# A vision-tower kernel on eight cores: token tables by a three-term recurrence, and a delta rule on 32x32 blocks without DRAM round trips

## What was changed

The fine and coarse factors of the table are made by a three-term recurrence: from two start values each, `e[lo + m] = a * e[lo] - b * e[lo - m]` at distances 1, 2 and 4, in 6 pieces of 32 tokens (`params`, `build`); the sines are taken of 11 multiples of the angle for each token. Two evacuations with 0/1 selectors and a 32x32 block transpose (`evac`, `rows_`) bring the rows into the token order of a chunk. The delta rule lies on the partitions as 4 head pairs of 2 x 16; its operands are 32x32 blocks, half zero by a selector (`pair`, `minus`), its layout changes are block transposes on VectorE, and its cumulated decays are products with a constant triangle (`upto`). All DRAM scratch is gone, with GpSimd's tables, expansions and solutions. ScalarE's function tables are loaded by explicit calls, and the orders of all engines are new. The diff, cut:

```diff
--- before.py
+++ after.py
...
+        def dve_order(params, build, rows_, codes, normalise, take_, gates, expand, relate, invert, factors, recur, output,
+                      attend, hidden, down):
+            params(0)
+            build(0)
+            build(1)
+            rows_(0)
+            normalise(0)
+            params(1)
             codes(0)
+            build(2)
+            take_(0)
+            gates(0)
+            expand(0)
             codes(1)
+            relate(0)
+            invert(0)
+            factors(0)
             codes(2)
+            build(3)
+            recur(0, 0)
+            rows_(1)
+            recur(0, 1)
+            normalise(1)
+            recur(0, 2)
+            params(2)
+            recur(0, 3)
+            build(4)
+            output(0)
             codes(3)
+            take_(1)
+            gates(1)
+            attend(0)
+            expand(1)
+            build(5)
+            rows_(2)
+            normalise(2)
             codes(4)
             codes(5)
+            relate(1)
             codes(6)
             codes(7)
+            codes(8)
             invert(1)
+            factors(1)
             hidden(0, 0)
+            recur(1, 0)
             hidden(0, 1)
+            recur(1, 1)
             hidden(0, 2)
+            recur(1, 2)
             hidden(0, 3)
+            recur(1, 3)
             hidden(0, 4)
             hidden(0, 5)
             output(1)
+            take_(2)
+            gates(2)
             expand(2)
+            relate(2)
+            down(0)
             attend(1)
             invert(2)
+            factors(2)
             hidden(1, 0)
+            recur(2, 0)
             hidden(1, 1)
+            recur(2, 1)
             hidden(1, 2)
             recur(2, 2)
             hidden(1, 3)
             recur(2, 3)
             hidden(1, 4)
             hidden(1, 5)
             output(2)
+            down(1)
             attend(2)
+            for j in range(6):
+                hidden(2, j)
             down(2)
...
+        def tiles():
+            for u in range(U):
+                for r in range(HP):
+                    yield u, slice(32 * r, 32 * r + 32)
...
-            def made(c):
-                sp.wait_ge(a_hsb, 2 * c + 2)
-                for g in range(4):
-                    for b in range(B):
-                        src = hsb[32 * g + NA * b:32 * g + NA * b + NA, :].rearrange("a (q l) -> a q l", l=NB)
-                        dst = hd[b, c * TC + g:(c + 1) * TC:4, :].rearrange("q (a l) -> a q l", l=NB)
-                        sp.dma_start(dst, src).then_inc(a_hout, 16)
-                sp.wait_ge(a_hout, 16 * 8 * (c + 1))
-                for b in range(B):
-                    sp.dma_start(htok[b * TC:(b + 1) * TC, c, :], hd[b, c * TC:(c + 1) * TC, :]).then_inc(a_hin, 16)
...
+            def angles(c):
+                ts = slice(c * TC, (c + 1) * TC)
+                ang, trg = (angle[:, h * NK * TC:(h + 1) * NK * TC] for h in range(2))
+                step(dve.tensor_tensor(ang.rearrange("p (k t) -> p k t", t=TC), u1[:, ts].unsqueeze(1).to_broadcast([P, NK, TC]),
+                                       multiple.unsqueeze(2).to_broadcast([P, NK, TC]), ALU.mult))
+                for o, (first, last) in enumerate(((0, 3), (3, 4), (4, 5), (5, NK))):
+                    go(dve.tensor_scalar(trg[:, first * TC:last * TC], ang[:, first * TC:last * TC], offs[:, o:o + 1], ROUND, ALU.add, ALU.add))
+                settle()
+                dve.scalar_tensor_tensor(trg, trg, ROUND, ang, ALU.subtract, ALU.subtract).then_inc(a_ang, 1)
...
+            def params(c):
+                ts = slice(c * TC, (c + 1) * TC)
+                if c:
+                    angles(c)
+                trg = angle[:, NK * TC:].rearrange("p (k t) -> p k t", t=TC)
+                st = begin[:, c % 2]
+                tmp = scr[:, 0:TC]
+                low, high = (scr[:, TC * (1 + 2 * h):TC * (3 + 2 * h)].rearrange("p (b t) -> p b t", b=B) for h in range(2))
+                dve.wait_ge(a_pow, NPOW - 1)
+                dve.wait_ge(a_trig, 4 * (c + 1))
+                if c >= 2:
+                    dve.wait_ge(a_start, 2 * c - 2)
+                go(dve.tensor_tensor(st[:, :, 0, 1], power[:, 0, ts], trg[:, 0], ALU.mult))
+                go(dve.tensor_tensor(tmp, power[:, 0, ts], power[:, 4, ts], ALU.mult))
+                go(dve.tensor_tensor(st[:, :, 1, 0], power[:, 4, ts], trg[:, 1], ALU.mult))
+                go(dve.tensor_tensor(trg[:, 3:5], trg[:, 3:5], power[:, 5, ts].unsqueeze(1).to_broadcast([P, 2, TC]), ALU.mult))
+                for kind in range(2):
+                    go(dve.scalar_tensor_tensor(coef[:, c % 2, 0, :, :, kind], trg[:, 5 + 3 * kind:8 + 3 * kind], 2.0, power[:, 5 * kind:5 * kind + 3, ts], ALU.mult, ALU.mult))
+                settle()
+                go(dve.tensor_tensor(st[:, :, 1, 1], tmp, trg[:, 2], ALU.mult))
+                go(dve.tensor_tensor(low, trg[:, 3].unsqueeze(1).to_broadcast([P, B, TC]), dr[:, ts].rearrange("p t b -> p b t"), ALU.mult))
+                step(dve.tensor_tensor(high, trg[:, 4].unsqueeze(1).to_broadcast([P, B, TC]), di[:, ts].rearrange("p t b -> p b t"), ALU.mult))
+                dve.tensor_tensor(st[:, :, 2:4, 1].rearrange("p t b -> p b t"), low, high, ALU.add).then_inc(a_begin, 1)
+            def build(x):
+                c, half = x // 2, x % 2
+                ts = slice(TP * half, TP * half + TP)
+                dve.wait_ge(a_start, x + 1)
+                dve.wait_ge(a_side, 3 * (c + 1))
+                e = tab[:, x % 2].rearrange("p t (k d) e -> p (t k) d e", k=2)
+                for j, m in enumerate(LEVELS):
+                    full = [P, 2 * TP, 2, m]
+                    a, b = (coef[:, c % 2, o, j, ts].rearrange("p t k -> p (t k)").unsqueeze(2).unsqueeze(3).to_broadcast(full) for o in range(2))
+                    m1, m2 = (scr[:, h * C:h * C + 4 * TP * m].rearrange("p (n d e) -> p n d e", d=2, e=m) for h in range(2))
+                    for lo in (m, 2 * m):
+                        go(dve.tensor_tensor(m1, e[:, :, :, lo:lo + m], a, ALU.mult))
+                        go(dve.tensor_tensor(m2, e[:, :, :, lo - m:lo], b, ALU.mult))
+                        settle()
+                        i = dve.tensor_tensor(e[:, :, :, lo + m:lo + 2 * m], m1, m2, ALU.subtract)
+                        if m == LEVELS[-1] and lo == 2 * m:
+                            i.then_inc(a_tab, 1)
+                            dve.wait_ge(a_tab, x + 1)
+                        else:
+                            step(i)
+            def rows_(c):
+                dve.wait_ge(a_ev, 2 * c + 2)
+                t = scr[:, 0:2 * C]
+                dve.transpose(t, ex[:].rearrange("p l b q -> p (l b q)")).then_inc(a_turned, 1)
+                dve.wait_ge(a_turned, c + 1)
+                halves = t.rearrange("p (l b a) -> p b a l", b=B, a=NA)
+                dve.tensor_tensor(htok[:, c, :].rearrange("p (a l) -> p a l", l=NB), halves[:, 0], halves[:, 1], ALU.add).then_inc(a_rows, 1)
+                dve.wait_ge(a_rows, c + 1)
...
-                if x >= 2:
-                    dve.wait_ge(a_h, x - 1)
-                dve.wait_ge(a_ang, 3 * min(x + 2, (x // XC + 1) * XC))
-                full = [P, TS, B, NA]
-                l1, l2 = (a.rearrange("p t (b a) -> p t b a", b=B) for a in (lft[:, x % 2], lft2))
-                go(dve.tensor_tensor(l1, tab[:, 0].unsqueeze(2).to_broadcast(full), dr[:, ts].unsqueeze(3).to_broadcast(full), ALU.mult))
-                step(dve.tensor_tensor(l2, tab[:, 1].unsqueeze(2).to_broadcast(full), di[:, ts].unsqueeze(3).to_broadcast(full), ALU.mult))
-                dve.tensor_tensor(l1, l1, l2, ALU.add).then_inc(a_lft, 1)
-            def mix(x):
-                angles(x)
-                if x % XC:
-                    left(x - 1)
...
             def expand(c):
...
+            def relate(c):
+                dve.wait_ge(g_dd, c + 1)
+                step(dve.tensor_tensor(dn, dd, causal.unsqueeze(1).to_broadcast([P, NBLK, SUB]), ALU.mult))
+                dve.wait_ge(k_ps, c + 1)
+                e = scr[:, 0:C].rearrange("p (i h n) -> p h n i", h=2, n=NBLK)
+                kk = ps[:, 3, :].rearrange("p (n q i) -> p q n i", q=2, i=SUB)
+                dve.wait_ge(r_o, NS * c)
+                for h in range(2):
+                    go(dve.scalar_tensor_tensor(e[:, h], kk[:, 0], minus[:, h:h + 1], dd, ALU.mult, ALU.mult))
+                for h in range(2):
+                    dve.scalar_tensor_tensor(pb[:, :, SUB * h:SUB * h + SUB], kk[:, 1], pair[:, h:h + 1], dn, ALU.mult, ALU.mult).then_inc(k_free, 1)
+                settle()
+                step(dve.transpose(scr[:, C:2 * C], scr[:, 0:C]))
+                halves = scr[:, C:2 * C].rearrange("p (i h j) -> p h i j", h=2, j=SUB)
+                step(dve.tensor_tensor(am[:, 0:256].rearrange("p (i j) -> p i j", j=SUB), halves[:, 0], halves[:, 1], ALU.add))
...
+            def factors(c):
```

(140 more changed lines are left out.)

1314 lines of the change are left out of this document (454 added, 860 removed).

## The computation

```python
# L0_tok: x (16, 192, 64, 2) holds complex coefficients C; the result is (16, 192, 512)
A = -exp(inv_A_real) + 1j * A_imag                       # (192 tokens, 64 states)
dtA = A * exp(log_dt)[:, None]
C = (B_ * C) * (exp(dtA) - 1.0) / A
V = exp(dtA[:, :, None] * arange(512))                   # the token table
h = 2.0 * einsum('chn,hnl->chl', C, V).real

# L0_attn on layernorm(h): q, k (16 heads x 16), v, g_out (16 heads x 32), conv of 4 taps, silu
beta = sigmoid(x @ b_w.T + b_bias + beta_bias) * 2.0
g = -exp(A_log) * softplus(x @ a_w.T + dt_bias)
q = l2norm(q) * 16 ** -0.5; k = l2norm(k)
def step(S, inp):                                        # over 192 tokens
    S = S * exp(g_t)[..., None, None]
    delta = (v_t - einsum('bhk,bhkv->bhv', k_t, S)) * b_t[..., None]
    S = S + einsum('bhk,bhv->bhkv', k_t, delta)
    return S, einsum('bhk,bhkv->bhv', q_t, S)
o = o * rsqrt(mean(o * o) + eps) * silu(g_out)
h = h + o @ o_w.T

# L0_ffn on layernorm(h): 4-bit weights with scales, 512 -> 2 x 1408 -> 512
y = (silu(gate) * up) @ w_down.T
h = h + y / sqrt(mean(y * y) + 1e-6)
```

## Baseline

| | |
|---|---|
| time, median of 3 | 511.83 us (511.44 to 513.72) |
| span of the profiled execution (slowest core) | 511.3 us |
| spans of the 8 cores | 501.5 to 511.3 us |
| TensorE matmul busy | 250.7 us (49%), 2016 instructions |
| TensorE weight load busy | 182.2 us (36%) |
| VectorE busy | 361.8 us (71%), 914 instructions |
| ScalarE busy | 150.7 us (29%), 292 instructions |
| GpSimd busy | 136.0 us (27%), 130 instructions |
| DMA | 18.86 MB in 35312 packets |
| chain that ended last | VectorE 54%, TensorE 28%, issue 11%, ScalarE 4% |

### Its profile

How to read it: one execution, slowest core, us unless ns; L and a number is a source line. 1 busy time by engine, 2 the same in 40 slices (tenths; PEclk the granted TensorE clock), 3 DMA queues, 4 the chain that set the end, 5 groups by cost and what they waited for, 6 DMA issues and landing times.

```text
span 511.3 us, 6198 instructions; the slowest of 8 cores (501.5 to 511.3 us)
## 1 busy us (share of the span) xinstructions
PE 250.7 (49%) x2016; PEld 182.2 (36%) x2016; DVE 361.8 (71%) x914; ACT 150.7 (29%) x292; POOL 136.0 (27%) x130
## 2 busy tenths in 40 slices
PE   0000010005342016648434186987866998694994
PEld 0000000005322014327311085665822786332981
DVE  6999999998989998755989997241897633235012
ACT  1312021403453232318545212224633012322000
POOL 0401714573146025600371006200370042000000
PEclk9999999999857556958755677995975999977898
DMA  8920301031002230100002120100003310000000
GB/s 216 288 29 17 68 0 32 15 89 31 4 4 41 64 65 0 18 26 2 1 4 41 57 56 17 43 0 2 4 3 69 93 30 0 1 1 1 21 1 21
DMA packets 35312, 18.86 MB, mean 37 GB/s; under 512 B 27728, under 2 KB 30416, under 8 KB 35280
## 3 DMA queue, kind: packets, MB, share of 16 engines
q1 hardware_dynamic: 35280, 18.47, 15.6%
HBM read 14.35 MB, written 4.11 MB: 36 GB/s over the span
## 4 chain that ended last, share of the span: by engine, by line
DVE 54%; PE 28%; issue 11%; ACT 4%; DMA 1%; DVEq 0%; SPq 0%; ACTq 0%
PE ps L1510 12%; PE ps L1663 4%; DVE trig L947 4%; PE ps L1590 4%; DVE trig L950 3%; DVE lft L967 3%; PE ps L1668 3%; DVE cv L1018 2%; DVE ph_b L968 2%; DVE ph_b L939 2%; DVE wgu L927 2%; DVE trig L959 2%; DVE arena L1056 2%; DVE ph_a L937 2%; DVE arena L923 2%
## 5 line engine op out<-in xcount | busy, mean ns | idle before, releaser
L1522 PE MATMUL ps<-rgt,lft 128*32 128x32 f32 x384 | 10.4, 237 | 143.3 <-DVE lft L969 86.5
L1510 PE MATMUL ps<-x2T,wgu 128*128 128x128 f32 x528 | 66.1, 290 | 0.8 <-ACT x2T L1441 0.7
L1510 PEld LDWEIGHTS ps<-x2T,wgu 128*128 128x128 f32 x528 | 64.9, 205 | 2.1 <-ACT x2T L1441 1.1
L1522 PEld LDWEIGHTS ps<-rgt,lft 128*32 128x32 f32 x384 | 8.1, 144 | 147.4 <-issue 145.0
L1305 ACT ACTIVATE trig<-trig,consts 128x128 f32<-128x128 f32 (+1 forms) x72 | 26.5, 427 | 91.6 <-DVE trig L950 91.4
L1205 POOL TENSOR_TENSOR rgt<-trig,mag 128x256 f32<-128x256 f32 x24 | 18.5, 770 | 125.9 <-ACT trig L1305 119.9
L1590 PE MATMUL ps<-arena 128*128 128x256 f32 x96 | 27.4, 435 | 11.7 <-DVE arena L1110 10.7
L1505 PE MATMUL ps<-consts,xn 128*128 128x128 f32 x24 | 6.6, 430 | 47.0 <-ACT xn L1316 26.3
L1259 POOL TENSOR_TENSOR arena<-pzh,consts 128x256 f32<-128x256 f32 x36 | 25.3, 733 | 13.7 <-PE ps L1590 13.7
L1243 POOL TENSOR_TENSOR arena<-cv,consts 128x512 f32<-128x512 f32 x12 | 17.1, 1453 | 41.4 <-ACT cv L1347 41.4
L1510 PEld LDWEIGHTS ps<-xT,wqkv 128*128 128x128 f32 x192 | 26.6, 224 | 3.8 <-issue 2.7
(11 more groups left out here) (226 smaller groups left out, 668.3 us busy)
## 6 DMA issues: line engine op xcount, KB each, us to landing
wqkv<-in_wqkv SPq DMA_DIRECT2D x1, 2048.0 KB, 14.0
eg<-eg_scratch SPq DMA_DIRECT2D x12, 132.0 KB, 2.9
arena<-in_gup SPq DMA_DIRECT2D x8, 176.0 KB, 3.1
wg<-in_wg SPq DMA_DIRECT2D x1, 1024.0 KB, 17.4
wo<-in_wo SPq DMA_DIRECT2D x1, 1024.0 KB, 18.8
arena<-in_dnp SPq DMA_DIRECT2D x4, 256.0 KB, 3.4
pz_scratch<-pz SPq DMA_DIRECT2D x3, 264.0 KB, 2.1
pzh<-pz_scratch SPq DMA_DIRECT2D x3, 264.0 KB, 3.7
```

The costliest lines, as they stand in the source:

```text
L1510: i = pe.matmul(dst, left(k), right(k), start=(k == 0), stop=(k == n - 1))
L1522: i = pe.matmul(ps[32 * g:32 * g + 32, 0, q * NB:(q + 1) * NB], lft[:, x % 2, t, :], rgt[:, x % 2, t, :], start=True, stop=True)
```

## On the chip

The kernel now needs 6.0% less time.

| | before | after |
|---|---|---|
| time | 512.24 us, median of 6 (511.44 to 513.93) | 482.60 us, median of 6 (480.28 to 496.35) |
| ratio | | 0.9395, 95% interval 0.9364 to 0.9426 |
| span of the profiled execution | 511.3 us | 479.9 us |
| VectorE busy | 361.8 us, 914 instructions | 265.7 us, 689 |
| GpSimd busy | 136.0 us | 50.8 us |

The kernel is 6.05% faster, inside the forecast range and 20 us short of its centre.

A forecast was written before the change was run, and what follows sets the result against it. VectorE was taken to bound the table stage and, with each chunk's DRAM round trips, when recurrences begin. 273 us to the second recurrence + 44 + 42 + 44 + 60 tail = 463 us, 8 times in 10 between 433 and 492.

The forecast's parts named there:

- The claim that VectorE bounds the table stage: While the token tables are made, VectorE sets the time: 24 pieces, one turn each, some 105 us in all.
- The size of the table's work: Table work on VectorE, with angles, start values and turned rows: 80 us after the change against 105 before.
- the price of a new piece: One of six new table pieces on VectorE, 18 operations of 128, 256 and 512 elements: about 8.5 us.
- The start of the second recurrence: With the new VectorE order laid end to end, it starts at about 273 us instead of 314.
- The removed DRAM trips: The z, kk, pz, eg and v trips go, listed among the savings without a time of their own.
- recurrence with the hidden pieces of chunk 0: Second recurrence: four recurrence steps with the six hidden pieces of chunk 0 between them, 44 us.
- recurrence with the hidden pieces of chunk 1: Third recurrence, after the 42 us stretch: 44 us again.
- the strongest way to a slower kernel: Recurrence steps wait for hidden pieces on TensorE and ScalarE, the selector chain across engines; 25 us lost per chunk, about 520 us.
- The step that failed: Between second and third recurrence: 42 us, where the old kernel needs more for its trips.
- The tail: After the third recurrence, output, projection, second normalisation, six hidden pieces and down: 60 us against 67, nearly all kept.

## Afterwards

### Why the prediction was right, and which of its terms were off

**The main cause.** VectorE's time ahead of the second recurrence sets the end, and the change took 69 us of busy time from it there, of which 34 us turned into new idle time; the second recurrence came 37 us sooner and the end 31. Shown in two ways. With the table operations of the changed kernel done twice, 51 us more of VectorE, the kernel took 535.1 us instead of 481.1, and the second recurrence started 53 us later. With VectorE's instructions left alone and GpSimd brought back to about its old load, VectorE's busy time rose by 52 us and the kernel took 532.4 us. The second shows the less visible half: the table took VectorE 131 us before, and now 61 us for its pieces and some 23 us for angles, start values and turned rows. Of these 46 us an estimated 26 are not fewer operations but less sharing: a piece before took 5.45 us on the mean and 4.0 undisturbed, 35 us in 24 pieces, against 9 us left after. The other 23 of the 69 us were taken from other pieces, the masked expansions among them; no run puts those back one by one.

**The claim that VectorE bounds the table stage** held: added VectorE work moved the end by its full length. The size of the table's work was forecast as 105 us before and 80 us after, from two neighbouring turns 4.39 us apart; it was 131 and some 85. So 46 us went where 25 were forecast, the price of a new piece was right (8.5 us forecast, 8.7 measured), and the old work was priced too low.

**The start of the second recurrence** was forecast at 273 us by laying VectorE's order end to end, and came at 283. That it came so close is partly luck. VectorE's own work up to there is 211 us; the other 72 us are waits for other engines, against 39 us before, and the prediction names no waits in this sum. More saved work than forecast and more waiting than forecast nearly cancelled.

**The removed DRAM trips** were listed beside the rest without a price. With three of them a chunk put back the kernel took 502.0 us. That is 21 us more, an upper bound for these three, since nothing stood beside them, where in the kernel before VectorE waited 1.5 us in all for such transfers; the stage from the first normalised chunk to its recurrence took 82 us before and 83 us after, without any trips. Their removal alone is not the gain.

**The order of the decodings** of the 4-bit weights gained nothing: with all of them put early again the kernel took 481.7 us.

**The terms of the sum**, on the profiled core. The measured ones are cut at the first hidden piece of each chunk, which starts just ahead of its recurrence (279.0 and 282.8 us, 377.5 and 381.1 us):

| part | forecast | measured |
|---|---|---|
| up to the second recurrence | 273 | 279 |
| recurrence with the hidden pieces of chunk 0 | 44 | 37 |
| up to the third recurrence | 42 | 61 |
| recurrence with the hidden pieces of chunk 1 | 44 | 34 |
| tail | 60 | 69 |

The hidden pieces with recurrence steps between them were cheaper than forecast: one state product of 32 narrow matmuls took 0.45 us, a step and a hidden piece 7 us together. So the strongest way to a slower kernel, that each step would wait for a hidden piece, was no danger. Its price was added up wrong as well: 25 us lost in each of three chunks on top of 463 is 538 us, and not the 520 given.

**The step that failed** is the 42 us, with the reason that the old kernel needs more there for its trips. For the same pieces, from the first projection of chunk 2 to the first hidden piece of chunk 1, the old kernel needed 47 us, trips included (354.9 to 401.9 us), and the new one 61 without any (316.5 to 377.5). So 42 us was already less than the old order took, and the new order made it 14 us longer instead of shorter. The new TensorE order put four things one behind another in one PSUM bank: the down product of chunk 0, then, only after VectorE had emptied the bank (4.2 us), the output projection of chunk 1, then, after the normalisation (5.7 us), the transposes, then the gate product, and only then the first hidden piece. With the old order and a second PSUM bank given back, that stretch shrank on the same core from 61 to 43 us (313.6 to 356.5 us), and the cores whose clock was not lowered ended 19 us earlier, at 458 us on the median. The two were changed together, so their shares are not known. Moving VectorE's inverse out of this stretch had changed nothing, 482.8 us: it had run in the shadow of TensorE's queue.

**The tail** was forecast 7 us shorter than before and wasn't shorter (69 us against 67). It has the same six hidden pieces (22.5 us) and down product (9.5 us), and the projection waits there too until VectorE has emptied the bank (4.1 us). The prediction gives no reason for the 7 us.

The clock had a share that the sum left out. In the stretch from 316 to 377 us TensorE's granted clock was 0.78 on the mean, with four waits of 4 to 8 us in it. The first 2.6 us of the gate product there ran at a granted 0.50, the lower of the two levels (1.2 of 2.4 GHz), and the product took 5.7 us; in the variant, where it followed the projections after 1.5 us, it ran at 1.00 and took 3.84 us. The output projection took 5.36 us against 3.67 and the transposes 1.11 against 0.60, so some 4 of the 18 us between the two stretches are the clock. The Trainium skill, in "TensorE: Matmul & The Clock Gate", Part 1, says that the array runs at 1.2 GHz after idling and reaches 2.4 GHz only when kept busy; these rows agree.

### What to carry to other kernels

Add up the time of the in-order engine that sets a stage, contention included, and its waits at fixed places beside it: 72 idle us here did not absorb any of 51 us of added work, and of 69 us of work taken away 34 turned into new waits. Work taken from GpSimd can be worth much although GpSimd is far from full: 92 us of its products cost 51 us, through VectorE. And when an order is rewritten, follow every engine's queue between two milestones: four pieces in one PSUM bank, one behind another in a new order, cost 19 us that no busy share shows.

### What the runs showed of the hardware that I had not expected

- Beside steady GpSimd products, VectorE operations with two inputs in SBUF took 1.20 to 1.31 us instead of 0.69 at 512 elements, and the taps at 128 elements 0.73 us each instead of 0.29. Where GpSimd ran its own taps beside them in the kernel after, the same twelve took 10.51 us, three times their 3.49. The Trainium skill, in "Advanced Engine Details and Errata", Miscellaneous Facts, says that GpSimd shares a read and a write interface with VectorE and conflicts with instructions that have two SBUF inputs; the trace agrees in kind, and the factor of the operations named here is 1.7 to 3.
- A group of 32 fp32 matmuls of 32x32, on four row groups, took 0.45 us, 14 ns each.
- Block transposes of fp32 on VectorE took 0.70 us for 512 elements, as a multiplication of that size does (0.69), 1.25 us for 1024, and 0.99 to 1.07 us for 512 with a scattered output.
